# The sum of x and the landmark attention moves into the landmark part

## The diff under test

The landmark part now normalizes its result and adds x to it, in place in `stream`. For a lane's first three sequences this stands in the slots that open the lane's next sequence; for the last one two slots are added. The tile `x_buf` is loaded for the next sequence as soon as the sum has been formed. In the second part the sum in `stream` is the running x, `x_buf` (now never loaded there) holds the block's working values, and a sequence opens with only one normalization; PE's idle slots there fall from four to two. The result is stored from `stream`.

```diff
--- before.py
+++ after.py
@@ -428,7 +428,8 @@
 
         two_ = Signals(nc, top, "nystrom")
         kern_in, gram_in = ([Loads(nc, top, f"load_{name}_lane{lane}") for lane in range(LANES)] for name in ("kern2", "gram"))
-        a_done = {}
+        x_done = {}
+        tokens_of = lambda b: stream[:, TPS * b:TPS * b + TPS, :]
 
         def of_quad(dram, b, g):
 
@@ -566,15 +567,19 @@
                         mm = pe.transpose(b1[:, i * P:(i + 1) * P], rows[:, i * P:(i + 1) * P], ident[:, :])
                     mm.then_inc(*did("pe.x"))
                     yield
+            yield
+            yield
 
         def act_nystrom(lane):
             did, at = two_.of(lane)
             b0, b1, two = psum[:, 2 * lane, :], psum[:, 2 * lane + 1, :], both(lane)
             st, part, lin, diff, sep, turned, rows = views(lane)
             sm = small[lane]
-            for b in a_of[lane]:
+            for n, b in enumerate(a_of[lane]):
                 act.wait_ge(*at("pe.turned"))
                 act.activation(feat[lane], b0[:, 0:SEQ], ACT.Copy).then_inc(*did("act.copied"))
+                if n:
+                    act_rstd(lane)
                 yield
                 act.wait_ge(*at("pe.projected"))
                 act.activation(q_t[lane], b0[:, 0:SEQ], ACT.Identity, bias=bq[:, 0:1], scale=root_scale)
@@ -637,12 +645,17 @@
             st, part, lin, diff, sep, turned, rows = views(lane)
             sm = small[lane]
             v_in = v_ext[lane][:, :, :, 0:HD_A]
-            for b in a_of[lane]:
+            for n, b in enumerate(a_of[lane]):
+                if n:
+                    dve.wait_ge(*at("dve.written"))
+                    dve_stats(lane, tokens_of(a_of[lane][n - 1]))
                 yield
                 dve.wait_ge(*at("pe.projected"))
                 for i in range(TPS):
                     dve.tensor_tensor(v_in[:, i], b1[:, P * i:P * i + P].rearrange("p (h d) -> p h d", d=HD_A),
                                       bv[:, :].rearrange("p (h d) -> p h d", d=HD_A), ALU.add)
+                if n:
+                    dve_scale(lane, tokens_of(a_of[lane][n - 1]), tokens_of(a_of[lane][n - 1]))
                 yield
                 dve.wait_ge(*at("act.qk"))
                 q2 = q_t[lane].rearrange("p (m s) -> p m s", s=2)
@@ -714,9 +727,12 @@
                             x[:, 4 * i:4 * i + 4, 0:HD_A].rearrange("p (k j) d -> p k j d", k=2),
                             bc(sm[:, 24 + 4 * i:28 + 4 * i].rearrange("p (k j) -> p k j", k=2), HD_A), ALU.mult)
                     mark.then_inc(*did("dve.written"))
-                    if g == QUADS - 1:
-                        a_done[b] = at("dve.written")
-                    yield
+                    yield
+            dve.wait_ge(*at("dve.written"))
+            dve_stats(lane, tokens_of(b))
+            yield
+            dve_scale(lane, tokens_of(b), tokens_of(b))
+            yield
 
         def pool_nystrom(lane):
             did, at = two_.of(lane)
@@ -727,8 +743,21 @@
                 two_heads = pick[:, 4 + 2 * (g // 2):6 + 2 * (g // 2)]
                 return src.unsqueeze(1).broadcast_to([P, 2, P]), bc(two_heads, P)
 
-            for b in a_of[lane]:
-                yield
+            def residual(b):
+
+                did_, at_ = seq.of(lane)
+                pool.wait_ge(*x_in[lane].all())
+                pool.wait_ge(*at_("dve.scaled"))
+                pool.tensor_tensor(tokens_of(b), tokens_of(b), x_buf[lane][:, :, :], ALU.add).then_inc(*did_("pool.x"))
+                x_done[b] = at_("pool.x")
+                if b != a_of[lane][-1]:
+                    sp.wait_ge(*at_("pool.x"))
+                    sp.dma_start(x_buf[lane][:, :, :], x_dram[:, TPS * (b + LANES):TPS * (b + LANES) + TPS, :]).then_inc(*x_in[lane].one())
+
+            for n, b in enumerate(a_of[lane]):
+                yield
+                if n:
+                    residual(a_of[lane][n - 1])
                 yield
                 pool.wait_ge(*at("dve.lm"))
                 pool.tensor_tensor(sep, *half_of(0, q_lm[lane]), ALU.mult).then_inc(*did("pool.sep"))
@@ -752,6 +781,9 @@
                         pool.wait_ge(*at("pe.row"))
                         pool.tensor_tensor(sep, *half_of(g + 1, q_lm[lane]), ALU.mult).then_inc(*did("pool.sep"))
                     yield
+            yield
+            residual(b)
+            yield
 
 
 
@@ -791,39 +823,32 @@
                 mark = dve.tensor_scalar(dst[:, i, :], src[:, i, :], mv[:, i, 0:1], rs[:, i:i + 1], ALU.subtract, ALU.mult)
             mark.then_inc(*did("dve.scaled"))
 
-        def dve_residual(lane, x, here, again):
-
-            did, at = seq.of(lane)
+
+        def dve_close(lane, here):
             dve_stats(lane, here)
             yield
             dve_scale(lane, here, here)
             yield
-            if again:
-                dve.wait_ge(*at("pool.x"))
-                dve_stats(lane, x)
-                yield
-                dve_scale(lane, here, x)
-                yield
-
-        def act_residual(lane, again):
+
+        def dve_open(lane, x, here):
+            did, at = seq.of(lane)
+            dve.wait_ge(*at("pool.x"))
+            dve_stats(lane, x)
+            yield
+            dve_scale(lane, here, x)
+            yield
+
+        def act_norm(lane):
             act_rstd(lane)
             yield
             yield
-            if again:
-                act_rstd(lane)
-                yield
-                yield
-
-        def pool_residual(lane, x, here, again):
-            did, at = seq.of(lane)
-            yield
-            pool.wait_ge(*x_in[lane].all())
+
+        def pool_close(lane, x, here):
+            did, at = seq.of(lane)
+            yield
             pool.wait_ge(*at("dve.scaled"))
-            pool.tensor_tensor(x if again else here, x, here, ALU.add).then_inc(*did("pool.x"))
-            yield
-            if again:
-                yield
-                yield
+            pool.tensor_tensor(x, x, here, ALU.add).then_inc(*did("pool.x"))
+            yield
 
         def idle(n):
             for _ in range(n):
@@ -1496,9 +1521,9 @@
 
         def pe_sequences(lane):
             did, at = seq.of(lane)
+            here = x_buf[lane][:, :, :]
             for b in b_of[lane]:
-                here = stream[:, TPS * b:TPS * b + TPS, :]
-                yield from idle(4)
+                yield from idle(2)
                 pe.wait_ge(*at("dve.scaled"))
                 for layer in range(2):
                     yield from pe_local(lane, layer, here)
@@ -1513,28 +1538,31 @@
 
         def act_sequences(lane):
             for b in b_of[lane]:
-                yield from act_residual(lane, True)
+                yield from act_norm(lane)
                 for layer in range(2):
                     yield from act_local(lane, layer)
                     yield from act_forward(lane, layer)
-                yield from act_residual(lane, True)
+                yield from act_norm(lane)
+                yield from act_norm(lane)
                 yield from act_causal(lane)
-                yield from act_residual(lane, True)
+                yield from act_norm(lane)
+                yield from act_norm(lane)
                 yield from act_experts(lane)
-                yield from act_residual(lane, False)
+                yield from act_norm(lane)
 
         def dve_sequences(lane):
             did, at = seq.of(lane)
+            here = x_buf[lane][:, :, :]
             for b in b_of[lane]:
-                x, here = x_buf[lane][:, :, :], stream[:, TPS * b:TPS * b + TPS, :]
-                dve.wait_ge(*a_done[b])
+                x = tokens_of(b)
+                dve.wait_ge(*x_done[b])
                 dve.memset(feats[lane][64:P, 0:1], 0.0)
                 if b == 0:
                     for n in range(2):
                         dve.wait_ge(*b_load[n].all())
                         dve.tensor_tensor(rope[n][:, :, :, :], rope[n][:, :, :, :],
                                           gain[n][:, :, :].unsqueeze(2).broadcast_to([P, 4, TPS, HD_B]), ALU.mult).then_inc(tables, 1)
-                yield from dve_residual(lane, x, here, True)
+                yield from dve_open(lane, x, here)
                 for layer in range(2):
                     yield from dve_local(lane, layer, here)
                     if layer == 0 and b == 0:
@@ -1545,30 +1573,32 @@
                         mark.then_inc(tables, 1)
                     yield from dve_forward(lane, layer, here)
                 dve.wait_ge(*at("dve.here"))
-                yield from dve_residual(lane, x, here, True)
+                yield from dve_close(lane, here)
+                yield from dve_open(lane, x, here)
                 yield from dve_causal(lane, here)
                 dve.wait_ge(*at("dve.written"))
-                yield from dve_residual(lane, x, here, True)
+                yield from dve_close(lane, here)
+                yield from dve_open(lane, x, here)
```

(20 more changed lines are left out.)

## The program it belongs to

```python
x = L0_attn_x                                   # (16, 256, 128)
x = x + ln(landmark_attention(ln(x)))           # 16 heads of 8, 128 landmarks, six steps of an iterative inverse
x = x + ln(two_local_layers(ln(x)))             # window of 64, 8 heads of 64, then a gated feed-forward, twice
x = x + ln(causal_attention(ln(x)))             # 16 heads of 8, a slope per head
x = x + ln(top_2_of_8_experts(ln(x)))
```

## Baseline

| | before |
|---|---|
| median of three executions | 3058.26 us |
| the profiled execution | 3057.25 us, span 3055.9 us |
| PE busy | 2705.0 us (89%) |
| DVE busy | 2037.2 us (67%) |
| ACT busy | 1936.7 us (63%) |
| POOL busy | 1267.0 us (41%) |
| chain that ended last | PE 61%, ACT 15%, DVE 13% |

### One profiled run, no edit

One profiled execution on the slowest core, in us unless ns is written; L12 is line 12 of the kernel. 1 busy time (PEld: TensorE's weight loads), 2 busy tenths in 40 slices (PEclk: granted clock), 3 DMA queues, 4 the chain that ended last, 5 costly groups with the idle time before them and its releaser, 6 DMA issues.

```text
span 3055.9 us, 57368 instructions
## 1 busy us (share of the span) xinstructions
PE 2705.0 (89%) x21315; PEld 2168.4 (71%) x21315; DVE 2037.2 (67%) x6381; ACT 1936.7 (63%) x4598; POOL 1267.0 (41%) x1316
## 2 busy tenths in 40 slices
PE   5998999999999999998899868998779988699986
PEld 3667888888888888886677645776447765477754
DVE  5886776777676767777656567565685655866555
ACT  4764545555555554555687767777767877678684
POOL 2433444444444434446663118541075610558100
PEclk9999999999999999999899989999889999799996
DMA  5551110100101100000000000000000000000000
GB/s 169 189 203 40 32 33 26 32 29 29 32 25 32 33 28 29 29 22 1 1 1 1 1 8 8 1 1 1 5 11 1 1 1 2 11 5 1 1 2 8
DMA packets 72152, 82.88 MB, mean 27 GB/s; under 512 B 6976, under 2 KB 54208, under 8 KB 71872
## 3 DMA queue, kind: packets, MB, share of 16 engines
q1 hardware_dynamic: 71872, 79.20, 8.0%
HBM read 43.53 MB, written 35.65 MB: 26 GB/s over the span
## 4 chain that ended last, share of the span: by engine, by line
PE 61%; ACT 15%; DVE 13%; issue 2%; POOL 2%; POOLq 0%; DVEq 0%
PE psum L518 10%; PE psum L523 10%; PE psum L882 4%; PE psum L936 3%; ACT work L1012 3%; PE psum L1275 3%; PE psum L1165 2%; ACT work L1318 2%; PE psum L1284 2%; PE psum L490 2%; ACT work L1323 2%; PE psum L919 2%; PE psum L951 2%; PE psum L498 2%; PE psum L928 2%
## 5 line engine op out<-in xcount | busy, mean ns | idle before, releaser
L743 POOL TENSOR_TENSOR work<-work 128x544 f32<-128x544 f32 (+1 forms) x384 | 444.0, 1160 | 651.2 <-DVE work L674 606.8
L518 PE MATMUL psum<-work 128*128 128x136 f32 x3072 | 422.0, 282 | 24.6 <-DVE work L680 23.9
L523 PE MATMUL psum<-work 128*128 128x136 f32 x3072 | 431.8, 285 | 7.7 <-DVE work L674 7.7
L523 PEld LDWEIGHTS psum<-work 128*128 128x128 f32 x3072 | 381.0, 190 | 52.8 <-issue 38.3
L518 PEld LDWEIGHTS psum<-work 128*128 128x128 f32 x3072 | 381.6, 190 | 42.8 <-DVE work L680 32.3
L613 ACT ACTIVATE work<-work 128x544 f32<-128x544 f32 (+1 forms) x320 | 184.8, 589 | 333.5 <-DVE work L680 333.5
L674 DVE SCALAR_TENSOR_TENSOR work<-work,psum 128x544 f32<-128x544 f32 x384 | 276.0, 719 | 110.4 <-PE psum L518 108.6
L680 DVE SCALAR_TENSOR_TENSOR work<-psum,work 128x544 f32<-128x544 f32 x320 | 229.9, 722 | 131.2 <-PE psum L523 93.8
L852 DVE CUSTOM_DVE_ANT_0 work<-psum,c_bias 128x128 f32<-128x128 f32 (+1 forms) x512 | 151.9, 354 | 136.5 <-PE psum L1275 136.4
L882 PE MATMUL psum<-b_wqkv,feat 128*128 128x512 f32 x384 | 197.2, 638 | 46.7 <-ACT work L967 35.9
L1012 ACT ACTIVATE work<-work,small 128x128 f32<-128x128 f32 (+1 forms) x512 | 222.1, 511 | 19.3 <-DVE small L1065 18.8
(11 more groups left out here) (252 smaller groups left out, 6260.3 us busy)
## 6 DMA issues: line engine op xcount, KB each, us to landing
k_turn<-gram SPq DMA_DIRECT2D x64, 256.0 KB, 2.9
k_turn<-kern SPq DMA_DIRECT2D x64, 256.0 KB, 3.1
kern<-work SPq DMA_DIRECT2D x32, 256.0 KB, 2.5
gram<-work SPq DMA_DIRECT2D x32, 256.0 KB, 2.8
kern<-q_turn SPq DMA_DIRECT2D x32, 256.0 KB, 2.4
gram<-k_turn SPq DMA_DIRECT2D x32, 256.0 KB, 2.8
stream<-in_x SPq DMA_DIRECT2D x4, 512.0 KB, 6.3
x<-in_x SPq DMA_DIRECT2D x16, 128.0 KB, 2.4
```

The costliest lines, as they stand in the source:

```text
L518: mm = pe.matmul(out_of(j), st[:, j, 0:P], st[:, j, :], start=True, stop=True)
L523: mm = pe.matmul(out_of(j), diff[:, j, 0:P], diff[:, j, :], start=True, stop=True)
L743: pool.tensor_tensor(lin[:, :, columns], part[:, :, columns], diff[:, :, columns], ALU.subtract).then_inc(*did("pool.lin"))
```

## Expected

PE was taken to pace the landmark part, and DVE work on the chain the second part's openings. Gains of 12 us (DVE) and some 4 us (add waits), less 4 us of landmark stalls, net 12 us less: 3046 us, range 3026 to 3066.

## Measured

Change in run time: +0.71%.

The changed kernel took 3076.88 us (median of five, 3075.69 to 3080.23), the kernel before 3058.26 us in the same comparison (3048.97 to 3064.32). The ratio is 1.0071, 95% interval 1.0048 to 1.0095: slower by 0.7%, and outside the range of the prediction. One of nine executions of a later kernel, the one with the whole order of the hand-over put back, took 5191.76 us for a reason that no trace shows; it stands in no ratio.

What follows compares the result with a forecast made beforehand.

Steps and rivals of the forecast that it cites:

- The landmark part takes the chains for about 4 us: Landmark part: 24 us of DVE come in where PE rarely waits; 4 us charged for stalls of in-order queues.
- Taking 24 us of DVE out of the openings is worth 12 us, with another 4 us for the waits for the add: net 12: Second part's four openings: roughly half of 24 us DVE on the path, plus some 4 us add waits; net includes landmark charge.
- the rows of the chain that it points to: Profile rows cited for second-part openings: their statistics and scalings said to lie on the chain that ended last.
- the path named, through DVE: Second part's openings: roughly half of the moved 24 us of DVE, 12 us, was on the path.
- Two empty PE slots per sequence go, and the other lanes' work in them only packs closer: Second part's openings: two empty PE slots per sequence go; other lanes' work stays and packs closer, so little more gain.
- The case named for the other side: Landmark PE loses near-full rate about 1.5 us per sixteen chains; second part only packs closer: about 3078 us; slower, 0.11.

Runs made afterwards that it cites:

- the first four experiments: Changed kernel with: two empty slots back ahead of openings (3048.38 us); rope-table products back (3079.89); whole hand-over order back (3071.40); both orders back (3043.51). Kernel before: 3051.03 us.

## Looking back

### Why the prediction was wrong

**The main cause.** The change shortened the opening of a sequence in the second part by two slots, and so moved what follows two slots closer to the end of the other lanes' sequences. With two empty slots put back ahead of each opening, and all the moved work left where the change had put it, the kernel took 3048.38 us, 0.9980 of the kernel before, where the changed kernel stood at 1.0071. That is (1.0071 - 0.9980) x 3051 = 28 us for an edit that adds nothing but empty slots; with the order at the hand-over between the two parts put back in both kernels the same slots were worth 3071.40 - 3043.51 = 27.9 us. What the profiles show at the wraps, where one sequence of a lane ends and its next begins, is waiting. Over the same work of about 100 us PE was idle for 33.9 us, and with the slots put back for 24.1 to 27.6 us, at nearly the same busy time (76.8 us, and 76.7 to 77.6 us). Two single waits of 12.5 and 12.2 us stood where the longest had been 7.0 us, behind a gate chain of another lane's experts, of 4.4 us at one of them and 7.3 us at the other, on DVE and a GELU with two table loads of 1.28 us on ACT. The three stretches with a wrap were 20.5 us longer in all. Another 6.9 us between the two profiled executions stood in a stretch where both kernels do the same in the same order, and went with TensorE's clock. So the price of the short openings is shown by the edit; that the two long waits carry all of it is not shown.

**The landmark part takes the chains for about 4 us.** The direction was right and the price too high. PE was busy 381 of 400 us there before and after, and the twelve chains that stand under a next sequence's projections cost about 0.5 us in all: of the 3.3 us by which the second part started late, 2.8 us were there before the first of them ran.

**Taking 24 us of DVE out of the openings is worth 12 us, with another 4 us for the waits for the add: net 12.** The direction was right, and the size came out lower, though not clear of the noise. With the wraps as long as before, and the order at the hand-over from one part to the other as before, what is left of the change is the moved work, and that kernel took 3043.51 us against 3051.03 us: 7.5 us less, ratio 0.9971 (0.9950 to 0.9991, which is 2.7 to 15 us). That the gain comes by the path named, through DVE, no run separates. The reading behind it was loose as well: of the rows of the chain that it points to, those from 1799.99 to 1800.84 us are the last normalization of a finished sequence, which sums into the output at 1801.58 us, and those at 1811.42 us are statistics of the running sum x. The change leaves both kinds in the second part. Of the moved work that piece of the chain holds one pair of scalings, 0.52 us at 1808.35 us.

**Two empty PE slots per sequence go, and the other lanes' work in them only packs closer.** This is the step that failed. I had counted the slots as room that is either used or saved. They are also a distance: they fix which step of one lane stands behind which step of another in four in-order queues. Taking them away did not save a few us but cost about 28. It is not their number that counts: with two slots added ahead of the causal attention instead, which makes a sequence as long again as before, the kernel took 3107.41 us, the 12 us waits stayed, and the stretch at the wrap stayed at about 111 us, as in the changed kernel. The sum also had no term for the clock, and the lower level was granted for 357.9 us of the span instead of 323.2 us.

**The case named for the other side.** Its time, 3078 us, was very near, but in the main for the wrong reason: I had put the stalls into the landmark part, where nothing was lost. It also said that the second part would gain nothing from fewer slots, and did not see that it would lose by them.

**The hand-over from the first part to the second.** The hand-over looked like a cause of its own, since in the profiled execution 8.9 us of the 19.7 us were lost between PE's first transpose of the second part (the first local transpose) and lane 0's first store of a result. Putting its order back gave 1.0057 instead of 1.0071, which is within the intervals. Two kernels with the changed order at the hand-over, one with two slots ahead of the openings and one with two slots behind them, ran that same stretch in 388.6 and 388.5 us instead of 395.5 us. So most of the 8.9 us is no effect of that order.

**What stays open.** With the two slots behind the opening's normalization instead of ahead of it, the 12 us waits were gone from the profile of the fastest of six executions (3057.78 us; the longest wait was 7.6 us), but over all six the ratio stayed at 1.0072 (1.0042 to 1.0101). The other five were granted a lower mean clock, 0.940 to 0.944 instead of 0.946, and were not traced. So it was not settled whether the early opening has a cost of its own, or how much of the 28 us is waiting and how much is the clock that goes with it. A change of the five slots between the lanes, which alters what meets what and leaves the opening alone, was not tried.

### What to carry to other kernels

Where lanes are interleaved by slots and every engine takes its queue in order, an empty slot is not free room but a distance between lanes: removing work together with its slots is two changes, and the second has to be judged from what then meets what. Keep the slots first, measure the moved work alone, and then move the distances one at a time. Here a row of tiny dependent operations on DVE, and on ACT a wait followed by two table loads, stood ahead of the step that PE needed.

### What the runs showed of the hardware

**A scaling on DVE can be held by a whole burst on POOL.** In the changed kernel one pair of scalings of normally 0.34 us each took 5.91 us, one of them 5.65 us. DVE:

```profile
1456.51 5.91 DVE L823 TENSOR_SCALAR x<-stream,small 128x128 f32<-128x128 f32 x2
```

POOL in the same time:

```profile
1456.44 0.76 POOL L1125 TENSOR_TENSOR work<-work,b_rope 128x256 f32<-128x256 f32 x1
1457.12 2.52 POOL L1133 TENSOR_TENSOR work<-work,b_rope 128x512 f32<-128x512 f32 x2
1459.58 2.50 POOL L1138 TENSOR_TENSOR work<-work 128x512 f32<-128x512 f32 x2
```

The scaling ended with the last of the row, at 1462.1 us. In the kernel before, no scaling without a POOL operation beside it took over 0.35 us, and the longest beside one took 1.41 us. The long one cost little here: two faster kernels, with 3048.38 and 3043.51 us, had one of 6.08 us each. The Trainium skill, page "SBUF — State Buffer", section "Terms", says that DVE and GpSimd arbitrate for a shared port pair which is held for a full instruction while the other blocks. The durations fit the blocking; here it went on over five POOL instructions in a row.

**The same order of work has more than one pace, by the clock.** In the kernel with the slots behind the opening the stretches between lane 0's stores took 395.8, 402.9 and 395.8 us. The middle one had 75.2 us at the 1.2 GHz level, the others 57.9 us each. It fell back by about 3.3 us in each of three places where PE was busy and was granted the lower level for 6.8 us, at 2285.5, 2309.4 and 2425.5 us, and won some 2 to 3 us back elsewhere. In the changed kernel the half clock came at the same places every time, 39.0 us in the first part of each wrap, with 13.7 us at a stretch in and behind each of the two long PE waits. Whole executions show the same: of the 27 of the kernel before that were timed beside the first four experiments, the nine with a mean granted clock of 0.951 or 0.952 took 3043.46 to 3049.39 us, and the three with 0.944 to 0.946 took 3060.47 to 3066.02 us.
